# Perceiver layer on one core: units of work in another order, and the context's low parts moved from GpSimd to VectorE

**Profiler page.** The page is one execution under the profiler, slowest core; times in us unless marked ns, Lnnn a source line. Parts: engine busy times, 40 slices in busy tenths (PEclk is TensorE's granted clock), DMA queues, the critical chain, the costliest instruction groups (busy, mean ns, idle before and its releaser), DMA issues.

```text
span 367.8 us, 6414 instructions
## 1 busy us (share of the span) xinstructions
PE 350.3 (95%) x2370; PEld 302.1 (82%) x2370; DVE 207.0 (56%) x525; ACT 130.4 (35%) x272; POOL 93.1 (25%) x80
## 2 busy tenths in 40 slices
PE   8999999999999999999999999799999999689995
PEld 6899988999989989989989989688776968335583
DVE  4864564546446355454555554245847958875446
ACT  3331215443233232423324355633236325434300
POOL 1454710460500502302302655720000002231000
PEclk9999999999999999999999999999999999989999
DMA  7998438744854154244335559759369100700001
GB/s 250 380 271 200 128 102 206 215 127 114 298 157 108 47 171 117 47 136 119 91 110 159 175 177 291 292 246 324 130 230 396 62 2 2 287 0 2 0 0 57
DMA packets 29336, 57.24 MB, mean 156 GB/s; under 512 B 9600, under 2 KB 13312, under 8 KB 28032
## 3 DMA queue, kind: packets, MB, share of 16 engines
q1 hardware_dynamic: 26768, 54.67, 47.1%
q10 hardware_dynamic: 2544, 2.25, 2.1%
HBM read 37.11 MB, written 4.06 MB: 112 GB/s over the span
## 4 chain that ended last, share of the span: by engine, by line
PE 81%; DVE 8%; DMA 4%; ACT 2%; issue 2%; POOL 1%; SPq 0%; ACTq 0%; DVEq 0%; POOLq 0%
PE ps L1160 53%; PE ps L1286 6%; PE ps L1448 4%; PE ps L1306 3%; DMA kt<-kst 2%; DMA klat<-klst 2%; PE ps L1216 2%; PE ps L1357 2%; PE ps L1430 2%; PE ps L1288 1%; PE ps L1375 1%; PE ps L1414 1%; PE ps L1415 1%; ACT pr L647 1%; DVE kst L839 1%
## 5 line engine op out<-in xcount | busy, mean ns | idle before, releaser
L466 POOL TENSOR_TENSOR hl<-raw,hh 128x512 fp32r<-128x512 f32 x24 | 31.8, 1343 | 112.5 <-DVE hh L827 112.5
L647 ACT ACTIVATE pr<-ps,small 128x544 f32<-128x544 f32 x32 | 22.9, 715 | 81.2 <-PE ps L1307 81.2
L922 DVE RECIPROCAL small<-small 128x1 f32<-128x1 f32 x32 | 5.3, 164 | 73.1 <-ACT pr L647 73.1
L1160 PE MATMUL ps<-wvh,hh 128*128 128x384 f32 x128 | 44.8, 350 | 0.2 <-ACT v L608 0.2
L1160 PE MATMUL ps<-wvl,hh 128*128 128x384 f32 x128 | 43.2, 337 | 0.0
L1160 PE MATMUL ps<-wvh,hl 128*128 128x384 f32 x128 | 43.0, 336 | 0.0
L1160 PE MATMUL ps<-hh,wkh 128*128 128x512 f32 x84 | 34.1, 406 | 0.3 <-DVE hl L883 0.3
L1286 PE MATMUL ps<-pt,v 128*96 128x128 f32 x256 | 33.2, 273 | 0.0
L916 DVE TENSOR_REDUCE small<-ps 128x1 f32<-128x544 f32 x32 | 23.2, 725 | 17.5 <-PE ps L1160 16.5
L1160 PE MATMUL ps<-hl,wkh 128*128 128x512 f32 x84 | 33.0, 392 | 0.0
L1160 PE MATMUL ps<-hh,wkl 128*128 128x512 f32 x84 | 32.8, 391 | 0.0
(11 more groups left out here) (204 smaller groups left out, 790.4 us busy)
## 6 DMA issues: line engine op xcount, KB each, us to landing
wo<-in_wob SPq DMA_DIRECT2D x4, 2048.0 KB, 8.2
raw<-in_ctxT SPq DMA_DIRECT2D x28, 256.0 KB, 4.2
kt<-kst SPq DMA_DIRECT2D x16, 384.0 KB, 3.7
kt<-kst SPq DMA_DIRECT2D x16, 256.0 KB, 3.8
wq<-in_wqT SPq DMA_DIRECT2D x3, 1024.0 KB, 14.6
woxr<-in_woxT SPq DMA_DIRECT2D x3, 1024.0 KB, 7.1
wqb<-in_wqbn SPq DMA_DIRECT2D x1, 3072.0 KB, 11.0
kt<-kst SPq DMA_DIRECT2D x16, 128.0 KB, 3.6
```

The source lines that it names most:

```text
L466: pool.tensor_tensor(hl[par][:, k, :], raw[:, k, :], hh[par][:, k, :], ALU.subtract).then_inc(s_ctx_low, 1)
L647: act.activation(pr[:].rearrange("p (a k) -> p a k", a=2), ps[:, sbank(g):sbank(g) + 2, 0:HALF], ACT.Exp, bias=nm[:, g:g + 1], accum_out=r ...
L1160: mm = pe.matmul(o, w, m, start=first and i == 0, stop=last and i == 2)
```

**Old kernel.**

| what | value |
| --- | --- |
| time, median of 3 runs | 371.0 us (368.2 to 371.15) |
| profiled execution, time | 369.61 us |
| its span | 367.8 us |
| TensorE (PE) busy | 350.3 us, 95% of the span |
| weight loads (PEld) busy | 302.1 us, 82% |
| VectorE (DVE) busy | 207.0 us, 56% |
| ScalarE (ACT) busy | 130.4 us, 35% |
| GpSimd (POOL) busy | 93.1 us, 25% |
| mean granted TensorE clock | 0.995 of full |

**Reference program.**

```python
def reference(x, ctx, Wq, Wk, Wv, Wo, wq_a, q_norm_w, wq_b, wkv_a, kv_norm_w, wkv_b, wo, weight, bias):
    # x: 8 x 32 x 512, ctx: 8 x 512 x 512
    # cross attention: 16 heads of 96 on 4 key heads; keys and values from ctx and x together (544 rows)
    x = x + xattn(layernorm(x), ctx, Wq, Wk, Wv, Wo)
    # latent attention: 32 heads, query rank 192, key rank 64, rotary part 64,
    # causal over the 32 rows of each batch
    x = x + mla(layernorm(x), wq_a, q_norm_w, wq_b, wkv_a, kv_norm_w, wkv_b, wo)
    # a linear layer 512 -> 512 with fp16 weights and a bias
    x = x + (layernorm(x) @ weight.T + bias)
    return x
```

**Modification.** GpSimd's low parts of the context in the loop are computed by VectorE, behind each pair of casts; GpSimd keeps the cast of the queries. Units of work are put in another order on TensorE, ScalarE, VectorE and the DMA queue, in the loop's groups, in the last batches and in the latent attention. The combined weights use other PSUM banks from the seventh on, and the two halves of the last product exchange banks. The diff, cut to its core:

```diff
@@ -291,7 +290,13 @@
 
         def cbank(p):
 
-            return B_PAIR + p % 2 if p < HP else B_LAT + p % 2
+            if p < 6 or p == 8:
+                return B_PAIR + p % 2
+            return B_LAT + (p + (p > 8)) % 2
+
+        def pbank(t):
+
+            return B_PAIR + 1 - t
 
         def xbank(q):
 
@@ -416,11 +421,10 @@
                     out_weights(0)
                     sp.wait_ge(s_ctx_low, KC * B)
                     out_weights(1)
-                    keys(B - 1, par, 0, 2)
+                    keys(B - 1, par)
                     sp.wait_ge(s_q_low, B)
                     out_weights(2)
                     rope_save(2)
-                    keys(B - 1, par, 2, NK)
                 if left(b) == 1:
                     sp.wait_ge(s_scores, KV * (B - 1))
                     sp.dma_start(wa23[:], A["waT"][:, 2:4, :]).then_inc(s_wa, 16)
@@ -460,12 +464,6 @@
 
         @block.gpsimd
         def _(pool):
-            def low(b, par, k):
-
-                pool.wait_ge(s_ctx_high, KC * b + k + 1)
-                pool.tensor_tensor(hl[par][:, k, :], raw[:, k, :], hh[par][:, k, :],
-                                   ALU.subtract).then_inc(s_ctx_low, 1)
-
             def queries(b, par):
                 pool.tensor_copy(qc[par][:, 0], qT[:, :, bass.ds(b * S, S)]).then_inc(s_q_high, 1)
 
@@ -487,8 +485,6 @@
 
             def ahead_of(b, par):
                 if left(b) >= 2:
-                    for k in range(KC):
-                        low(b + 2, par, k)
                     pool.wait_ge(s_scores, KV * (b + 1))
                     queries(b + 2, par)
 
@@ -521,10 +517,10 @@
                     rope_low(2)
 
             each_batch(pool, beside)
-            wox_low(0, 10)
+            wox_low(0, 8)
             half_low(0)
             half_low(1)
-            wox_low(10, 12)
+            wox_low(8, 12)
 
             def stat(tile):
                 return tile.unsqueeze(2).to_broadcast([P, 16, 32])
@@ -665,8 +661,8 @@
                         v_out(b + 1, 1 - par, 2 * g - 1)
                     if left(b) == 2 and g == KV - 1:
                         wox_high(0, 2)
-                    if left(b) == 1 and g < 2:
-                        wox_high(4 * (g + 1), 4 * (g + 1) + 2)
+                    if left(b) == 1 and g == 0:
+                        wox_high(4, 6)
 
                     if not (first and g == 0):
                         act.wait_ge(s_attended, n)
@@ -687,7 +683,7 @@
                         half_high(0)
                         half_high(1)
                     if left(b) == 1 and g == 2:
-                        wox_high(10, 12)
+                        wox_high(8, 12)
 
             each_batch(act, softmax)
 
@@ -767,22 +763,28 @@
             absorbed_high(3)
             query_lat(1)
             key_out()
-            for q in range(2, 5):
-                query_lat(q)
-            for p in range(EARLY):
-                combined_high(p)
+            query_lat(2)
+            query_lat(3)
+            combined_high(0)
+            query_lat(4)
+            combined_high(1)
+            combined_high(2)
+            combined_high(3)
             query_lat(5)
             latent_exps(0)
+            query_lat(6)
             latent_exps(1)
-            query_lat(6)
             query_lat(7)
-            combined_high(EARLY)
+            combined_high(4)
+            combined_high(5)
             weighted_high(0)
-            for p in range(EARLY + 1, 9):
-                combined_high(p)
+            combined_high(6)
+            combined_high(7)
+            combined_high(8)
             latent_exps(2)
+            combined_high(9)
             latent_exps(3)
-            for p in range(9, 13):
+            for p in range(10, 13):
                 combined_high(p)
             weighted_high(1)
             for p in range(13, NPAIR):
@@ -825,6 +827,10 @@
             def high(b, par, k):
                 dve.wait_ge(s_ctx[k], 16 * (b + 1))
                 dve.tensor_copy(hh[par][:, k, :], raw[:, k, :]).then_inc(s_ctx_high, 1)
+
+            def low(b, par, k):
+                dve.wait_ge(s_ctx_high, KC * b + k + 1)
+                dve.tensor_tensor(hl[par][:, k, :], raw[:, k, :], hh[par][:, k, :], ALU.subtract).then_inc(s_ctx_low, 1)
 
             def turn_low(n, bank, hi, lo, first=0, last=TT):
 
@@ -959,14 +965,14 @@
                             dve.wait_ge(s_projected, NU * (b + 1))
                         high(b + 2, par, 2 * g)
                         high(b + 2, par, 2 * g + 1)
+                        low(b + 2, par, 2 * g)
+                        low(b + 2, par, 2 * g + 1)
+                    if ahead and g >= 2:
+                        k_low(b + 2, par, g - 2)
                     if ahead and g == KV - 1:
-                        k_low(b + 2, par, 1)
+                        query_low(b + 2, par)
                     if more or g + 2 < KV:
                         largest_negated(n + 2, (g + 2) % KV)
-                    if ahead and g == 2:
-                        k_low(b + 2, par, 0)
-                    if ahead and g == KV - 1:
-                        query_low(b + 2, par)
                     if last and g >= 1:
                         o_split(g - 1)
                     if last and g == 2:
@@ -983,20 +989,29 @@
             chain[:] = [before + links * PAIRS, 0]
             for b in range(2 * PAIRS + 1, B):
                 batch(b, b % 2)
+            o_out(B - 1, KV - 1)
+            o_split(KV - 1)
             dve.wait_ge(s_rope_saved, 96)
             normalise(2, 0, 1)
-            o_out(B - 1, KV - 1)
-            o_split(KV - 1)
             residual(1)
             normalise(3, 1, 2)
 
             def absorbed_low(m):
 
-                bank = B_S if m % 2 == 0 else B_PAIR
-                r = slice(8 * m, 8 * m + 8)
-                dve.wait_ge(s_absorbed_high, 2 * m + 2)
+                absorbed_low_first(m)
+                absorbed_low_rest(m)
+
+            def absorbed_low_first(m):
+
+                bank, r = B_S if m % 2 == 0 else B_PAIR, slice(8 * m, 8 * m + 8)
+                dve.wait_ge(s_absorbed_high, 2 * m + 1)
                 dve.tensor_tensor(wal[:, r, :], ps[:, bank, :].rearrange("p (h c) -> p h c", h=8),
                                   wah[:, r, :], ALU.subtract).then_inc(s_absorbed_low, 1)
+
+            def absorbed_low_rest(m):
+
+                bank, r = B_S if m % 2 == 0 else B_PAIR, slice(8 * m, 8 * m + 8)
+                dve.wait_ge(s_absorbed_high, 2 * m + 2)
                 dve.tensor_tensor(was[QB:P, r, :], ps[0:QB, bank + 1, :].rearrange("p (h c) -> p h c", h=8),
                                   was[0:QB, r, :], ALU.subtract).then_inc(s_absorbed_low, 1)
 
@@ -1023,7 +1038,9 @@
                                          op0=ALU.mult, op1=ALU.mult).then_inc(s_normed, 1)
                 if t == 0:
                     absorbed_low(0)
-                    absorbed_low(1)
+                    absorbed_low_first(1)
+                else:
+                    absorbed_low_rest(1)
             dve.wait_ge(s_latT_high, 2)
             dve.tensor_tensor(qlal[:], ps[:, B_PROJ, 0:TOK], qlah[:], ALU.subtract).then_inc(s_latT_low, 1)
             dve.tensor_tensor(qlbl[:], ps[:, B_PROJ, TOK:2 * TOK], qlbh[:], ALU.subtract).then_inc(s_latT_low, 1)
@@ -1097,38 +1114,41 @@
             rope(1)
             dve.wait_ge(s_keyT_out, 1)
             dve.stream_shuffle(kpT[:, 2], kpT[:, 1], PARTNER).then_inc(s_key_partner, 1)
-            for q in range(2, 5):
-                rope(q)
+            rope(2)
+            rope(3)
+            rope(4)
+            combined_low(0)
+            combined_low(1)
             mask(0)
             mask(1)
-            for p in range(EARLY):
-                combined_low(p)
+            combined_low(2)
+            combined_low(3)
             rope(5)
             largest(0)
             largest(1)
             rope(6)
+            rope(7)
             total(0)
             total(1)
-            rope(7)
+            combined_low(4)
             back(0)
             back(1)
-            combined_low(EARLY)
             mask(2)
             mask(3)
+            combined_low(5)
             weighted_low(0)
-            combined_low(5)
+            combined_low(6)
+            combined_low(7)
             largest(2)
-            combined_low(6)
+            combined_low(8)
             largest(3)
-            combined_low(7)
-            combined_low(8)
             combined_low(9)
             total(2)
             total(3)
             combined_low(10)
+            combined_low(11)
             back(2)
             back(3)
-            combined_low(11)
             combined_low(12)
             weighted_low(1)
             for p in range(13, NPAIR):
@@ -1312,23 +1332,25 @@
 
                     if g < 2 and more:
                         at = NK * KC + 2 * KC * g
-                        project(b + 1, 1 - par, at, at + KC)
-                        scores(b, par, g + 2)
```

(77 more changed lines are left out.)

**Effect.** New time over old: 0.973, so faster.

The changed kernel took 359.98 us (median of 4 executions, 358.62 to 360.83) against 370.01 us before (4 executions). The ratio is 0.973, 95% interval 0.967 to 0.979. The forecast was taken from 371.0 us, the median of three executions before; with a fourth it is 370.01 us.

The account below looks back on a forecast made before the run. TensorE was taken to bound the kernel, so the gain had to come from its idle time: 1.5 + 1.0 + 1.0 + 2.4 + 1.0 = 6.9 us, less about 0.5, so 6.4, from 371.0 to 364.6 us; range 360.8 to 368.8.

Parts of the forecast that it names:

- 1.5 + 1.0 = 2.5 us: Last two batches: the wait for GpSimd's output half goes, 1.5 us; output products fill waits for copied probabilities, perhaps 1.0 us.
- 2.4 + 1.0 = 3.4 us: Latent attention: more bank distance cuts the combined weights' wait by 2.4 us; the clock that followed idle time gives 1.0.
- The 0.5 us for waits that form again: Whole kernel: about 0.5 us taken off the summed gains for waits that form again.
- TensorE bounds the loop, so VectorE's extra work costs nothing there and the loop keeps its length: Loop: 2.8 us a batch of low parts fills about half an idle VectorE; the loop's length is unchanged.
- TensorE's wait for GpSimd's low part of the output half goes: Behind the loop: the low part runs before four low parts of weights, key copies are queued earlier; 1.5 us gained.
- Output products fill the wait for the copied probabilities in the last batch: Last batch: output products run during TensorE's waits for copied probabilities (1.8 us); perhaps 1.0 us gained.
- The last split of the output no longer stands behind a normalisation: Before the output product: the wait for the last split (1.0 us) goes; 1.0 us gained.
- The wait for the combined weights gives 2.4 of its 3.4 us, and the clock behind it 1.0: Latent attention: three combines run while VectorE splits weighted values, 2.4 us; the clock of 0.83 recovers, 1.0 us counted.
- The way to no gain: Behind the loop: VectorE, 8.14 us busy of 10, becomes the limit; time stays at 370 us (within 1%: 0.19).

**Why the prediction was right in direction and too small.**

The change makes the kernel 10 us faster (359.98 against 370.01 us), 6.4 us were forecast, and the time lies just below the range (360.8 to 368.8 us). **The main cause is the new order in the latent attention**, where TensorE had waited for VectorE, 3.4 us for the combined weights and 1.1 us ahead of the scores, with its clock at 0.83 behind: with that order and its PSUM banks alone put back the kernel took 365.58 us, so they are worth 5.6 us. The second cause is the order in the last two batches: with that alone put back it took 365.18 us, 5.2 us (4.6 of them in the trace of those batches). Against them stands one piece that costs 2.4 us: with it alone undone the kernel takes 357.55 us. The move of the low parts from GpSimd to VectorE is worth nothing that could be measured: with it alone undone the kernel takes 360.71 us, within the spread, and its loop is as long.

**The step that failed is the size of two terms of the sum.** For the last two batches the sum had 1.5 + 1.0 = 2.5 us, and the traces show 4.2: a weight cast ahead in ScalarE's list had held TensorE up twice, and the sum had one of the two. For the combined weights and the clock behind them it had 2.4 + 1.0 = 3.4 us, and the traces show 5.9: both were counted low, and a wait of 1.1 us beside them was left out. The 0.5 us for waits that form again failed the other way, with 2.8 us, and hid part of the miss: without that piece the kernel took 357.55 us, 3.3 us below the range. Of the 4.6 us between the forecast time (364.6) and the measured one, 1.0 is the time before, taken as 371.0 us from three executions and 370.01 us with a fourth.

- *TensorE bounds the loop, so VectorE's extra work costs nothing there and the loop keeps its length.* Right as to the move: with the low parts on either engine twenty groups of the loop take 130.74 or 130.73 us. Wrong by a little as to the length: before it was 131.46 us, and the whole loop became 1.0 us shorter while TensorE was shown as 100% busy in both traces. As giving the low parts back to GpSimd doesn't bring the time back, it comes from the order; in the new one TensorE's projections are no longer split around the scores, one switch between them less in each group, and some of VectorE's work is in another order. That the switch is what costs the 0.04 us a group is argued, not shown.

- *TensorE's wait for GpSimd's low part of the output half goes, as GpSimd takes it ahead of more weights and the key copies are queued earlier: 1.5 us.* The wait went, but the term was too small, and its cause was only half named. GpSimd was the last link of a chain that began on ScalarE: a weight cast that needed the key copies held up its list for 3.79 us, and a copy of probabilities and the casts of the output half, which needed nothing of it, stood behind. TensorE waited for the copy and, through GpSimd, for the half, so two groups of the second-last batch became 0.86 and 1.77 us shorter with the new lists, 2.6 in all (with TensorE's order alone put back, 0.3 of that went). GpSimd's own list held the half back by 0.43 us. That ScalarE's list is the root is read from the two timelines; its list and GpSimd's were not run by themselves. The prediction put part of the gain down to the DMA queue. With the queue alone put back the kernel took 359.71 us although the copies landed 8.8 instead of 4.3 us after their issue: beside the new lists the queue is worth nothing; under ScalarE's old list it was not tried. The Trainium skill says in "Perfetto Trace Analysis", section "Tensor Engine Instruction (MATMUL, LD_WEIGHTS)", that ScalarE, VectorE and GpSimd are "strict FIFO"; the trace agrees, as the copy of the probabilities came at 232.63 us, right behind the cast, and at 226.40 with the list changed.

- *Output products fill the wait for the copied probabilities in the last batch: 1.0 us.* The mechanism was right, and the term was too small by 0.5 us. The last batch's first two groups went from 4.75 and 4.77 to 3.79 us each, the third from 3.73 to 4.13, so 0.96 + 0.98 − 0.40 = 1.5 us came of it in that batch. With TensorE's order alone put back both groups take 4.77 us again.

- *The last split of the output no longer stands behind a normalisation: 1.0 us.* Right: 0.92 us between the last turn and the first absorbed weights, and a wait of 0.2 instead of 1.0 us. This term was not tried by itself.

- *The wait for the combined weights gives 2.4 of its 3.4 us, and the clock behind it 1.0.* The mechanism was right and the size too small: from the first queries to the linear layer 5.91 us were gained, against 3.4. Three things make up most of the difference. The wait fell from 3.4 to 0.5 us, 2.9 and not 2.4. The clock gave back about 1.6 us: behind the wait, two combines took 3.66 us where each takes 1.01 at full clock. And a wait of 1.1 us before the second half of the scores was left out of the sum; the list of waits gave it no engine ("issue"), and the scores started 0.10 us after VectorE had read the last rotary part of the queries (314.32 and 314.42 us), for which they wait and which the new order puts ahead of the row sums. With the old order back it is 1.2 us again. These make 2.2 of the 2.5 us; the rest is open.

- *Waits that form again: 0.5 us.* Too small: the stretch of the absorbed weights became 2.8 us longer. One low part of the absorbed weights was put behind the second RMS normalisation in VectorE's list, while TensorE's fourth block of absorbed weights needed the bank that it reads. TensorE waited 2.2 us, and its clock fell behind the wait in that execution. With the low part put back before the normalisation the wait is gone, the stretch takes 15.3 us instead of 18.4, and the kernel takes 357.55 us. This split stands in the diff, and the prediction passed over it.

- *The way to no gain: VectorE itself becomes the limit behind the loop, and the time stays.* It did not: VectorE is 9.24 us busy of 10 in the same part after, but what it does there is no longer ahead of what TensorE wants. The wait that is left is 0.5 us, for the split weighted values.

The measured terms (1.0 us in the loop, 4.2 in the last two batches, 0.9 at the last split, −2.8 at the absorbed weights and 5.9 from the queries to the linear layer) make 9.2 of the 9.5 us between the two profiled executions; the other 0.3 lie ahead of the loop, where runs of the same lists differ by more.

**What to carry to other kernels.**

A wait in an engine's list delays everything behind it, also what has nothing to do with it, as on ScalarE here. So when a wait names an engine, look at what that engine did just before: TensorE's wait for a low part from GpSimd began with ScalarE standing 3.79 us at a cast that needed a DMA, and with that cast moved in the list the DMA could land 4.5 us later without harm. Check every piece that a reorder delays as carefully as those that it brings forward: one low part put behind a normalisation took back 2.4 of the 12.4 us that the rest saved here, while the move of work from one engine to another was worth nothing, in a loop that TensorE fills (40.00 of 40.00 us busy, VectorE 20.06 before and 25.33 after).

**What the runs showed of the hardware that was not expected.**

TensorE's clock fell behind waits of about 2 us. In the kernel before, TensorE waited 2.00 us and then 0.86 us with one combine of 1.08 us between, and was granted 0.50 right after, the lower of its two levels (1.2 of 2.4 GHz):

```profile
322.00:323.00 1.00, 0.84 (x4) 0.20 (x4) 0.97 (x3) 0.00 (x0) 0.00 (x0) 1.00 0.00 0
323.00:324.00 1.00, 0.24 (x2) 0.00 (x0) 1.00 (x3) 0.59 (x1) 0.48 (x1) 0.98 0.00 0
324.00:327.00 3.00, 2.90 (x8) 0.59 (x8) 2.21 (x5) 0.89 (x2) 1.62 (x2) 0.50 0.00 0
```

Whether it fell changed from one execution to another. After the same wait of 2.2 us for the absorbed weights, the changed kernel's profiled execution shows a clock of 0.59 from 277 to 280 us, and a run of it with only the DMA queue as before shows 1.00 in the same three us; the changed kernel first:

```profile
277.00:280.00 3.00, 3.00 (x21) 2.56 (x18) 0.51 (x2) 1.51 (x4) 0.00 (x0) 0.59 0.84 355
```

```profile
277.00:280.00 3.00, 3.00 (x32) 2.61 (x31) 0.17 (x1) 1.58 (x5) 0.00 (x0) 1.00 0.97 410
```

The stretch from the first absorbed weights to the first queries took 281.41 − 262.99 = 18.4 us with the fall and 280.84 − 263.62 = 17.2 us without it, so one fall cost 1.2 us. Six of the traces have this wait of 2.2 us with the same lists around it: in three of them the stretch took 18.4 to 18.7 us, with a granted clock of 0.89 from 275 to 290 us, and in three 17.2 to 17.3 us, with 1.00. The four executions of the changed kernel had mean clocks of 0.995, 1.00, 1.00 and 0.995 and took 360.10, 359.85, 358.62 and 360.83 us, so such falls are probably part of their spread of 2.2 us. The Trainium skill tells of these two states of the clock in "TensorE: Matmul & The Clock Gate", section "What's actually happening", and says there that how many matmuls run slow at the start of a kernel varies from run to run. Here a stretch in the middle of a kernel varied, 0.59 against 1.00.
